# Row maxima from the start of three groups, lower operand strips copied mid-group, one projection moved into the next group

## The chip, the cores and the metric

The kernel runs on one core of a Trainium2 chip, as one program. The metric is the device time of one execution in microseconds (us). Before the change its median over three runs is 3999.77 us (3998.81 to 4001.02). One further execution was recorded by the hardware profiler; its rows are what is read here.

The engines: TensorE (PE in the profile; PEld is its weight load) multiplies, ScalarE (ACT) applies functions and copies, VectorE (DVE) does element-wise work and reductions, GpSimd (POOL) does masking and some element-wise work, SyncE (SP) only issues DMA transfers. Each engine runs its own list of instructions strictly in order and waits on semaphores.

## The reference

The program is one attention layer over 8 sequences of 1024 tokens, width 512, followed by a mixture-of-experts layer, each with a residual and a layer norm:

```python
q = split_heads(x @ Wq.T + bq); k = ...; v = ...          # 16 heads of 32
q_lr = einsum('bhtd,hdr->bhtr', q, Wq_lsr); k_lr = ...    # rank 32
scores = einsum('bhir,bhjr->bhij', q_lr, k_lr) / sqrt(32) # causal mask, softmax
y = einsum('bhij,bhjd->bhid', softmax(scores), v)
x = layernorm(x + y @ Wo.T + bo)
x = layernorm(x + experts(x))                             # 16 experts, top-k tokens each
```

The change touches the attention part alone. The softmax subtracts the true maximum of each query row, so every score is computed twice: once to find the row maxima, once, transposed, for the exponentials.

## The kernel before, in words

`build_attention` handles the 8 sequences (`b` in the code, batches) one after the other. The 16 heads form 4 groups of 4 heads. The work on one group is a **slot**; a batch is slots 0 to 3 and then a tail (output projection, layer norm, router, the next batch's `v`). The slots are software-pipelined two deep. In slot g the engines do, interleaved:

- **scores and exponentials of group g**: 12 steps k, four heads each. PE forms a 128 x (up to 512) block of transposed scores into one of three PSUM banks (L665), ACT takes the exponential into `probs` (L795). After the scores of step k come the `weigh` matmuls of step k-1 (L684): probabilities times `v` into `y_bank`, and times ones into `den_bank`.
- **row maxima of group g+1**: 48 score blocks, 12 for each head, into three shared PSUM banks (L622); DVE reduces each to a column of maxima (L851 where the causal mask is added, else L855). Then one transpose (`maxT`), and ACT and its DMA queue put minus the maxima into two rows of the `q_operands` of group g+1.
- **projections of group g+2**: four products of 12 matmuls (L653), each 512 columns: the lower and upper half of the tokens of q, and of k. ACT adds the bias and writes the high part into the tile `natural` (L734), DVE the low part (L842).

The order is written out by hand. `core_parts` lists 60 numbered **parts** of a slot: part 0 to 3 are the scores of step 0, and from there five parts a step, four heads' scores and then the `weigh` of the step before. So part 5k-1+h is the score (k,h), part 27 is (5,3), part 34 is (7,0), part 39 is (8,0). `MAX_AFTER[n]` says how many maxima follow part n, `PROJ_AFTER` after which parts the four projections stand, `INVERT_AFTER` where DVE takes reciprocals of softmax sums. All engines walk the same list.

**SP's list** is what the change and the steps of the prediction touch most. The matmuls of maxima and scores read their operands from `q_operands` and `k_operands`, two buffers, used by groups in turn. An operand holds three stacked 32-row **strips** of `natural` for each head. `strips(b, slot)` issues the copies for group slot+2: it waits until the last two projections of the slot have been drained (`await_parts`) and until all scores of the slot are done, since that group had the same buffer, and then issues 24 DMAs of 32 rows x 1024 columns (L441, L442), head by head. `load_w` (L427) then loads the 1 MB of projection weights for the *next* slot's projections into the single tile `wqk_group`; `load_x` (L422) loads the next batch's x into `natural`, after slot 1's strips and weights. In `run(b)` of SP all of these stand one behind the other:

```python
for slot in range(GROUPS - AHEAD):      # slots 0 and 1
    strips(b, slot)
    if more or slot + 1 < GROUPS - AHEAD:
        load_w((slot + AHEAD + 1) % GROUPS)
if more:
    load_x(b + 1, b * GROUPS + GROUPS)
    strips(b, GROUPS - 2)
```

The first projection of a slot waits on PE for `w_in`, the count of weight loads that have landed. In slot 2 ACT splits the new x into a high part (L709), between the exponentials of parts 34, 36, 39 and 41, and waits for `x_in` before the first of these. Group 2 of a batch is projected in its slot 0, group 3 in its slot 1; slots 2 and 3 project groups 0 and 1 of the next batch.

Of the kernel before, what the change touches and what calls it, by code (L numbers as in the profile page):

```python
# [15 lines left out]
P = 128  # L16
# [3 lines left out]
DH = 32  # L20
HG = P // DH
GROUPS = HEADS // HG
# [19 lines left out]
def raw(ap):  # L42

    return ap.bitcast(F32)
# [132 lines left out]
def max_steps():  # L177


    out = []  # L180
    for h in range(HG):
        out += [(h, it, it, 0, (it + 1) * P) for it in range(4)]
        out += [(h, it, it, 0, HALF) for it in range(4, TT)]
        out += [(h, it + 4, it, HALF, (it + 1) * P - HALF) for it in range(4, TT)]
    return out
# [8 lines left out]
MAX_AFTER = (0, 0, 0, 0, 0, 0, 0, 0, 0, 2, 2, 1, 1, 0, 3, 0, 0, 0, 3, 0,  # L194
             2, 0, 3, 1, 0, 0, 2, 0, 1, 2, 0, 1, 2, 1, 2, 0, 0, 2, 1, 1,
             0, 2, 2, 4, 1, 0, 1, 2, 1, 0, 1, 1, 0, 0, 0, 0, 0, 0, 0, 0)
PROJ_AFTER = (46, 47, 56, 57)
# [6 lines left out]
INVERT_AFTER = ((30, 42, 45, 45), (0, 4, 4, 5))  # L204
# [13 lines left out]
def plan_slot(g):  # L218


    order, done = [], 0
    for n, part in enumerate(core_parts()):
        if part[0] == "scores":
            order.append(("scores", g) + part[1:])
        else:
            order += [("values", g, part[1]), ("sums", g, part[1])]
        order += [("proj", g, i) for i, at in enumerate(PROJ_AFTER) if at == n]
        order += [("invert", g, 0, i) for i, at in enumerate(INVERT_AFTER[0]) if at == n]
        if g > 0:
            order += [("invert", g - 1, 1, i) for i, at in enumerate(INVERT_AFTER[1]) if at == n]  # L230
        order += [("max", g, i) for i in range(done, done + MAX_AFTER[n])]
        done += MAX_AFTER[n]
        if n == JOIN_AFTER:
            order.append(("maxT", g))
    assert done == len(max_steps())
    return order
# [20 lines left out]
def plan_lead():  # L257

    g, m = GROUPS - AHEAD, len(max_steps())
# [21 lines left out]
def build_attention(nc, w, x_dram, xT_dram, x1_dram, table, logits_dram, scratch, keep, NB):  # L281
    with ExitStack() as ctx:
# [44 lines left out]
        consts, strip_zero, strips_filled, own_zeros, ident_ready = sem("consts"), sem("strip_zero"), sem("strips_filled"), sem("own_zeros"), sem("ident_ready")  # L327
# [3 lines left out]
        sp_passed, pool_passed, dve_passed = sem("sp_passed"), sem("pool_passed"), sem("dve_passed")  # L331
        strips_sent = [sem(f"strips_sent{h}") for h in range(HG)]
# [12 lines left out]
        steps, maxes = attend_steps(), max_steps()  # L345
        NE, NM = len(steps), len(maxes)
# [55 lines left out]
        def await_parts(eng, passed, b, g, lead=False):  # L402

            _, at, off = scope(b, lead)
            for i in (2, 3):
                bank, turn = at[("proj", g, i)]
                plain(eng, bank_free[bank], off[bank] + turn + 1, passed)
# [9 lines left out]
        def _(sp):  # L417
            def load_x(b, n):

                for h in range(HG):  # L420
                    sp.wait_ge(strips_sent[h], n * STRIPS)
                sp.dma_start(nat[:], xT_dram.rearrange("(c p) t -> p c t", p=P)[:, :, bass.ds(b * T, T)]  # L422
                             ).then_inc(x_in, 16)
# [5 lines left out]
            def strips(b, slot, lead=False, heads=range(HG)):  # L429


                g = (slot + AHEAD) % GROUPS
                if 0 in heads:
                    await_parts(sp, sp_passed, b, slot, lead)
                    if not lead:
                        plain(sp, st_full, (b * GROUPS + slot + 1) * NE * HG, sp_passed)
                for h in heads:
                    src = slice(DH * h, DH * h + DH)
                    for s in range(3):
                        dst = slice(DH * s, DH * s + DH)  # L440
                        sp.dma_start(raw(q_ops[dst, g % 2, h, :]), nat[src, Q_STRIPS[s], :]).then_inc(strips_sent[h], 16)  # L441
                        sp.dma_start(raw(k_ops[dst, g % 2, h, :]), nat[src, 2 + K_STRIPS[s], :]).then_inc(strips_sent[h], 16)  # L442
# [56 lines left out]
        def _(pool):  # L499
# [10 lines left out]
                               pattern=[[-1, P]], channel_multiplier=1).then_inc(ident_ready, 1)  # L510
            pool.wait_ge(ident_ready, 1)
# [55 lines left out]
        def _(pe):  # L567
# [4 lines left out]
            def run(b, lead=False):  # L572
                order, at, off = scope(b, lead)
                nxt = 0 if lead else b * GROUPS + 1
                for item in order:
# [28 lines left out]
                    elif kind == "proj":  # L604
# [7 lines left out]
                        which, hh = i // 2, i % 2  # L612
# [3 lines left out]
                    elif kind == "max":  # L616
                        g, (h, _, it, k0, n) = item[1], maxes[item[2]]
                        if item[2] % 12 == 0:

                            pe.wait_ge(strips_sent[h], (1 if lead else nxt + g + 1) * STRIPS)  # L620
# [75 lines left out]
        def _(act):  # L696
            def run(b, lead=False):
                order, at, off = scope(b, lead)
                for item in order:
# [19 lines left out]
                    elif kind == "proj":  # L719
                        g, i = item[1], item[2]  # L720
                        which, hh = i // 2, i % 2
                        act.wait_ge(bank_full[bank], off[bank] + turn + 1)
                        if i == 0:
# [3 lines left out]
                            elif g == GROUPS - AHEAD:  # L727
                                act.wait_ge(x_split, 2 * (b + 2))
                            if not lead or g == GROUPS - 1:
# [81 lines left out]
        def _(dve):  # L811
            def run(b, lead=False):
                order, at, off = scope(b, lead)
                for item in order:
# [19 lines left out]
                    if kind == "proj":  # L834
                        g, i = item[1], item[2]
                        which, hh = i // 2, i % 2
# [9 lines left out]
                    elif kind == "max":  # L846
                        h, slot, it, k0, n = maxes[item[2]]
# [427 lines left out]
def build_experts(nc, w, table, list_dram, x1_dram, out_dram, NB):  # L1275
# [8 lines left out]
    with ExitStack() as ctx:  # L1284
# [39 lines left out]
        y_copied, out_ready, scattered, consts, zeroed = (sem("y_copied"), sem("out_ready"), sem("scattered"),  # L1324
                                                          sem("m_consts"), sem("m_zeroed"))
# [119 lines left out]
        def _(pool):  # L1445
            pool.memset(eps[:], EPS).then_inc(eps_ready, 1)
            pool.memset(ident[:], 0.0).then_inc(zeroed, 1)
            pool.wait_ge(zeroed, 1)
# [53 lines left out]
        def _(act):  # L1502
# [13 lines left out]
            act.wait_ge(consts, 1)  # L1516
# [190 lines left out]
        def _(pe):  # L1707
# [42 lines left out]
            pe.wait_ge(consts, 1)  # L1750
# [67 lines left out]
```

## Time and profile before

| | |
|---|---|
| median of three runs | 3999.77 us |
| profiled execution, its own time | 4006.51 us |
| its span, first to last instruction | 4004.8 us |
| busy share of the span: PE, DVE, ACT, POOL | 91%, 57%, 37%, 16% |
| attention slots and tails | about 147 to 2236 us of the span |

An engine's row in a timeline gives its start in us from the start of the span, how long it lasted, and how many instructions were merged into it; in brackets stands how long the engine sat idle before it and what ended that. Matmuls overlap, so the cost of one in a run is the distance from start to start, not its own length. "Busy" for PE includes matmuls that are stretched, so a PE that waits a little before each of several matmuls can still look busy.

### The profile page before, as it was taken

What the parts mean: (1) busy time and instruction counts of PE and PEld (TensorE: products, weight loads), DVE (VectorE), ACT (ScalarE), POOL (GpSimd) and SP (SyncE); (2) the same over time, 40 slices, a digit from 0 to 9 for tenths busy, and PEclk for the clock granted to TensorE, in tenths of its full rate; (3) what the DMA queues carried; (4) which work ended last, traced back from release to release, by engine and by line L of the source; (5) the groups of instructions that cost most, each with busy time, mean ns of one, the idle gap of its engine ahead of it and who ended that gap; (6) DMA issues with size and microseconds to landing.
All of it is one profiled execution on the core that took longest, in us unless ns stands there. A gap on an engine that the chain in (4) does not pass through costs nothing. (4 is left out here: it accounts for less than half of the span.)

```text
span 4004.8 us, 56465 instructions
## 1 busy us (share of the span) xinstructions
PE 3661.8 (91%) x20457; PEld 2508.7 (63%) x20457; DVE 2291.9 (57%) x5022; ACT 1476.8 (37%) x2763; POOL 658.8 (16%) x852
## 2 busy tenths in 40 slices
PE   4899999999999999999999716799999999999995
PEld 3555555555555555555555306688888888888884
DVE  2576665765665666656657376344544444445456
ACT  1243443443444434434434302333333333333335
POOL 2022121121121221211211200011111111111113
PEclk7999999999999999999999855899999999999997
DMA  5134233233433351433233200433444333334458
GB/s 164 43 106 133 60 96 117 50 105 101 107 81 88 88 143 49 107 106 74 82 101 75 75 0 6 145 117 121 124 128 123 119 117 116 121 117 128 123 167 307
DMA packets 188919, 423.54 MB, mean 106 GB/s; under 512 B 39840, under 2 KB 42912, under 8 KB 180512
## 3 DMA queue, kind: packets, MB, share of 16 engines
q1 hardware_dynamic: 162032, 367.97, 29.9%
q0 software_dynamic: 14400, 35.14, 4.4%
q10 hardware_dynamic: 12288, 17.83, 1.5%
q8 instruction: 118, 1.93, 0.2%
q14 instruction: 81, 0.66, 0.0%
HBM read 246.75 MB, written 72.38 MB: 80 GB/s over the span
## 5 line engine op out<-in xcount | busy, mean ns | idle before, releaser
L795 ACT ACTIVATE probs<-scores_t 128x512 f32<-128x512 f32 (+3 forms) x1536 | 662.3, 497 | 618.3 <-PE scores_t L665 564.9
L1717 PE MATMUL m_ps_h<-m_tokens_t,m_w_parts 128*128 128x512 f32 x3072 | 740.6, 391 | 1.6 <-DVE m_tokens_t L1599 1.6
L1717 PE MATMUL m_ps_y<-m_w_parts,m_hidden_parts 128*128 128x512 f32 x3072 | 737.4, 390 | 0.6
L1717 PEld LDWEIGHTS m_ps_y<-m_w_parts,m_hidden_parts 128*128 128x128 f32 x3072 | 575.4, 188 | 125.8 <-issue 6.2
L1717 PEld LDWEIGHTS m_ps_h<-m_tokens_t,m_w_parts 128*128 128x128 f32 x3072 | 576.1, 188 | 120.3 <-issue 2.0
L851 DVE CUSTOM_DVE_ANT_0 shared_banks<-shared_banks,mask_q_rows 128x128 f32<-128x128 f32 (+3 forms) x1024 | 478.9, 514 | 252.5 <-PE shared_banks L622 247.3
L622 PE MATMUL shared_banks<-k_operands,q_operands 96*128 96x512 f32 (+3 forms) x1536 | 501.9, 385 | 42.5 <-DVE max_slots L851 17.9
L665 PE MATMUL scores_t<-q_operands,k_operands 128*128 128x512 f32 (+3 forms) x1536 | 489.2, 376 | 35.1 <-ACT probs L795 27.0
L622 PEld LDWEIGHTS shared_banks<-k_operands,q_operands 96*128 96x128 f32 x1536 | 280.0, 191 | 302.1 <-issue 115.3
L1535 ACT ACTIVATE m_hidden<-m_ps_h,m_b 128x512 f32<-128x512 f32 x256 | 176.6, 690 | 792.1 <-PE m_ps_h L1717 779.0
L528 POOL TENSOR_SCALAR_AFFINE_SELECT probs<-probs 128x256 f32<-128x256 f32 x512 | 219.9, 432 | 1374.7 <-ACT probs L795 1373.9
L1626 DVE CAST m_hidden_parts<-m_hidden 128x512 fp32r<-128x512 f32 x256 | 112.6, 440 | 552.7 <-ACT m_hidden L1535 552.7
L665 PEld LDWEIGHTS scores_t<-q_operands,k_operands 128*128 128x128 f32 x1536 | 275.6, 191 | 205.2 <-ACT probs L795 100.9
L653 PE MATMUL shared_banks<-x_parts,wqk_group 128*128 128x512 f32 x1536 | 379.9, 399 | 18.9 <-DVE x_parts L911 18.2
L855 DVE TENSOR_REDUCE max_slots<-shared_banks 128x1 f32<-128x512 f32 x512 | 330.6, 682 | 71.2 <-PE shared_banks L622 71.2
L653 PEld LDWEIGHTS shared_banks<-x_parts,wqk_group 128*128 128x128 f32 x1536 | 286.3, 191 | 80.8 <-issue 19.0
L684 PE MATMUL y_bank<-probs,v_rows 128*32 128x512 f32 (+3 forms) x3072 | 333.7, 507 | 1.7 <-POOL probs L528 1.6
L684 PE MATMUL den_bank<-probs,ones_f 128*32 128x512 f32 (+3 forms) x3072 | 321.7, 491 | 0.0
L1474 POOL DMA_INDIRECT scratch_x<-m_out,m_idx x60 | 107.9, 1799 | 1071.8 <-DVE m_out L1653 1058.1
L653 PE MATMUL shared_banks<-wo_cols,y_cols 128*128 128x512 f32 x512 | 232.1, 599 | 0.4 <-ACT probs L766 0.4
L879 DVE RECIPROCAL denominators<-denominators 128x128 f32<-128x128 f32 x256 | 225.9, 922 | 1.1
L1591 DVE TENSOR_TENSOR m_w_parts<-m_w_raw,m_w_parts 128x1024 fp32r<-128x1024 f32 x128 | 156.4, 1223 | 99.3 <-ACT m_w_parts L1507 99.3
(218 smaller groups left out, 3211.9 us busy)
## 6 DMA issues: line engine op xcount, KB each, us to landing
m_w_raw<-in_w1T SPq DMA_DIRECT2D x64, 1024.0 KB, 5.2
m_w_raw<-in_w2T SPq DMA_DIRECT2D x64, 1024.0 KB, 7.5
q_operands<-natural SPq DMA_DIRECT2D x384, 128.0 KB, 2.5
k_operands<-natural SPq DMA_DIRECT2D x384, 128.0 KB, 2.5
wqk_group<-scratch_wqk SPq DMA_DIRECT2D x32, 1024.0 KB, 6.0
natural<-in_xT SPq DMA_DIRECT2D x8, 2048.0 KB, 9.5
x_residual<-in_x ACTq DMA_DIRECT2D x64, 256.0 KB, 2.9
scratch_x<-probs SPq DMA_DIRECT2D x64, 256.0 KB, 2.2
```

What stands on the lines that cost most here:

```text
L528: pool.affine_select(out=block, in_=block, compare_op=ALU.is_ge, fill=0.0, base=0, pattern=[[0, 2], [1, P]], channel_multiplier=-1).then_i ...
L622: pe.matmul(out[:, 0:n], q_ops[0:MAX_STRIP, buf, h, it * P:(it + 1) * P], k_ops[0:MAX_STRIP, buf, h, k0:k0 + n], start=True, stop=True).th ...
L653: mm = pe.matmul(out, a, c, start=(n == 0), stop=(n == len(pairs) - 1))
L665: pe.matmul(st[:, (HG * k + h) % SCORE_BANKS, c0:HALF], k_ops[:, buf, h, j * P:(j + 1) * P], q_ops[:, buf, h, hh * HALF + c0:(hh + 1) * HA ...
L684: mm = pe.matmul(bank[h * DH:(h + 1) * DH, c0:HALF], rows(h, j), probs[:, slot_of(k, h // 2), h % 2, c0:HALF], start=(j == 0), stop=(j == ...
L795: act.activation(probs[:, slot_of(k, h // 2), h % 2, c0:HALF], st[:, (HG * k + h) % SCORE_BANKS, c0:HALF], ACT.Exp, scale=SCALE).then_inc( ...
L851: dve.tensor_tensor_reduce(out=src[:, 0:n], in0=src[:, 0:n], in1=mask_q[:, HALF - n:HALF], scale=1.0, scalar=LOWEST, op0=ALU.add, op1=ALU.max,
L855: dve.tensor_reduce(mx[:, h, slot:slot + 1], src[:, 0:n], AX.X, ALU.max).then_inc(bank_free[bank], 1)
L879: dve.reciprocal(den[:, cols], den[:, cols]).then_inc(rden_ready, 1)
L1535: act.activation(h[:, f % 2, :], ps_h[:, f % 2, 0:CAP], ACT.Gelu, bias=b1[:, r, f:f + 1]).then_inc(gelu_done, 1)
L1591: dve.tensor_tensor(w1s[:, q, LO, n:n + 2, :], w1[:, q, n:n + 2, :], raw(w1s[:, q, HI, n:n + 2, :]), ALU.subtract).then_inc(w_lo, 1)
L1717: mm = pe.matmul(bank, a, b, start=(first and n == 0), stop=(final and n == len(pairs) - 1))
```

## The change

Four things change in slots 0 to 2; slot 3 and the tail keep the old tables.

1. **Maxima from the beginning.** Slots 0, 1 and 2 take a new table `MAX_EARLY`: maxima stand from part 0 on instead of from part 9. `max_steps(g)` orders them so that the 16 blocks of the lower half of the tokens (all heads) come first and the 32 of the upper half after. 16 stand in parts 0 to 18.
2. **Lower strips mid-group.** The projections become lower q, lower k, upper q, upper k, and in slots 0 and 1 the first two move from parts 46 and 47 to 27 and 42. `lower_strips` copies the lower 512 columns in the middle of the slot, 12 DMAs after each; `strips` then copies the upper 512 columns only, still with 24 DMAs. Slots 0 and 1 thus issue 48 copies of 32 x 512 instead of 24 of 32 x 1024. PE and ACT get waits on the new semaphores `lower_sent`.
3. **A held projection.** In slots 0 and 1 the fourth projection (upper k) leaves part 57 and stands in the next slot behind part 2, its third score.
4. **Reciprocals** of DVE are spread over parts 2, 6, 10, 14 instead of 0, 4, 4, 5. Two semaphores of set-up code are merged, which moves nothing.

The lists in which SP waits, copies and loads keep their sequence: strips, then weights, then x.

```diff
-MAX_AFTER = (0, 0, 0, 0, 0, 0, 0, 0, 0, 2, 2, 1, 1, 0, 3, 0, 0, 0, 3, 0,
...
-PROJ_AFTER = (46, 47, 56, 57)
+MAX_EARLY = (1, 1, 0, 2, 0, 2, 2, 1, 0, 0, 2, 1, 0, 0, 0, 3, 0, 0, 1, 1,
...
+MAX_AFTER = (MAX_EARLY,) * 3 + (MAX_LATE,)
+PROJ_AFTER = ((27, 42, 56, 57),) * HALVED + ((46, 47, 56, 57),) * 2
+LOWER_READ_AT = (3, 7)
+HELD = 2
+HELD_AFTER = 2
...
+        order += [("proj", g, i) for i, at in enumerate(PROJ_AFTER[g]) if at == n and not (i == 3 and g < HELD)]
+        if 0 < g <= HELD and n == HELD_AFTER:
+            order.append(("proj", g - 1, 3))
...
+            def lower_strips(b, slot):
+
+
+                g = (slot + AHEAD) % GROUPS
+                for i, (ops, order) in enumerate(((q_ops, Q_STRIPS), (k_ops, K_STRIPS))):
+                    await_parts(sp, sp_passed, b, slot, parts=(i,))
+                    plain(sp, st_full, ((b * GROUPS + slot) * NE + LOWER_READ_AT[i] + 1) * HG, sp_passed)
+                    for h in range(HG):
+                        src = slice(DH * h, DH * h + DH)
+                        for s in range(3):
+                            dst = slice(DH * s, DH * s + DH)
+                            sp.dma_start(raw(ops[dst, g % 2, h, 0:HALF]), nat[src, 2 * i + order[s], 0:HALF]
+                                         ).then_inc(lower_sent[h // 2], 16)
...
-                for slot in range(GROUPS - AHEAD):
-                    strips(b, slot)
+                for slot in range(HALVED):
+                    lower_strips(b, slot)
+                    strips(b, slot, first=HALF)
                     if more or slot + 1 < GROUPS - AHEAD:
                         load_w((slot + AHEAD + 1) % GROUPS)
```

**PE, from the end of slot 0 to the start of slot 1.** L653 (L689 in the changed kernel) is a projection, L665 (L701) a score, L622 (L658) a maximum, L684 (L720) `weigh`. Before:

```order
L653 MATMUL shared_banks<-x_parts,wqk_group 128x512 x12
L665 MATMUL scores_t<-q_operands,k_operands 128x128
L653 MATMUL shared_banks<-x_parts,wqk_group 128x512 x12
L684 MATMUL y_bank<-probs,v_rows 32x256 x4
L684 MATMUL den_bank<-probs,ones_f 32x256 x4
L684 MATMUL y_bank<-probs,v_rows 32x128 x4
L684 MATMUL den_bank<-probs,ones_f 32x128 x4
L665 MATMUL scores_t<-q_operands,k_operands 128x512 x4
L665 MATMUL scores_t<-q_operands,k_operands 128x384 x4
```

After, the same stretch:

```order
L689 MATMUL shared_banks<-x_parts,wqk_group 128x512 x12
L701 MATMUL scores_t<-q_operands,k_operands 128x128
L720 MATMUL y_bank<-probs,v_rows 32x256 x4
L720 MATMUL den_bank<-probs,ones_f 32x256 x4
L720 MATMUL y_bank<-probs,v_rows 32x128 x4
L720 MATMUL den_bank<-probs,ones_f 32x128 x4
L701 MATMUL scores_t<-q_operands,k_operands 128x512
L658 MATMUL shared_banks<-k_operands,q_operands 128x128
L701 MATMUL scores_t<-q_operands,k_operands 128x512
L658 MATMUL shared_banks<-k_operands,q_operands 128x256
L701 MATMUL scores_t<-q_operands,k_operands 128x512
L689 MATMUL shared_banks<-x_parts,wqk_group 128x512 x12
```

The second projection of the slot's end, the last reader of slot 0's weights, has moved behind the third score of slot 1, and maxima stand between the scores.

**PE, around part 27 (score (5,3)) of slot 1.** Before:

```order
L622 MATMUL shared_banks<-k_operands,q_operands 128x512
L665 MATMUL scores_t<-q_operands,k_operands 128x512 x3
L622 MATMUL shared_banks<-k_operands,q_operands 128x512 x2
L665 MATMUL scores_t<-q_operands,k_operands 128x512
L684 MATMUL y_bank<-probs,v_rows 32x512 x4
L684 MATMUL den_bank<-probs,ones_f 32x512 x4
```

After:

```order
L701 MATMUL scores_t<-q_operands,k_operands 128x512
L658 MATMUL shared_banks<-k_operands,q_operands 128x128
L658 MATMUL shared_banks<-k_operands,q_operands 128x256
L701 MATMUL scores_t<-q_operands,k_operands 128x512 x2
L658 MATMUL shared_banks<-k_operands,q_operands 128x384
L701 MATMUL scores_t<-q_operands,k_operands 128x512
L689 MATMUL shared_banks<-x_parts,wqk_group 128x512 x12
L658 MATMUL shared_banks<-k_operands,q_operands 128x512
L720 MATMUL y_bank<-probs,v_rows 32x512 x4
```

The slot's first projection, the first reader of the slot's own weights, now stands right behind score (5,3); before it stood 19 parts later.

**SP, where one slot's weight load meets the copies around it.** L441 and L442 (L473 and L475) are the strips, L458 the new lower strips, L427 (L445) the weights. Before:

```order
L442 DMA k_operands<-natural 32x1024
L427 DMA wqk_group<-scratch_wqk 128x2048
L441 DMA q_operands<-natural 32x1024
L442 DMA k_operands<-natural 32x1024
L441 DMA q_operands<-natural 32x1024
```

After:

```order
L475 DMA k_operands<-natural 32x1024
L445 DMA wqk_group<-scratch_wqk 128x2048
L458 DMA q_operands<-natural 32x512 x12
L458 DMA k_operands<-natural 32x512 x12
L473 DMA q_operands<-natural 32x512
L475 DMA k_operands<-natural 32x512
```

24 lower copies have come in ahead; the upper copies still number 24 in each slot, and the next weight load stands behind all of them, as before.

## Rows read from the trace of the kernel before

**Rows 1.** Waits of PE, 147 to 2236 us: us in total, times, longest.

```profile
PE scores_t L665 <- ACT probs L795: 27.0, 52, 2.4
...
PE shared_banks L622 <- DMA k_operands<-natural: 9.0, 22, 1.9
```

**Rows 2.** Timeline of PE, batch 1, end of slot 0 and slot 1.

```profile
463.22 2.96 PE L653 MATMUL shared_banks<-x_parts,wqk_group 128*128 128x512 f32 x12
466.01 0.22 PE L665 MATMUL scores_t<-q_operands,k_operands 128*128 128x128 f32 x1
466.07 2.96 PE L653 MATMUL shared_banks<-x_parts,wqk_group 128*128 128x512 f32 x12
...
470.40 0.96 PE L665 MATMUL scores_t<-q_operands,k_operands 128*128 128x512 f32 x3
...
473.90 1.06 PE L684 MATMUL y_bank<-probs,v_rows 128*32 128x512 f32 x8
...
486.14 0.86 PE L665 MATMUL scores_t<-q_operands,k_operands 128*128 128x512 f32 x3
486.84 0.63 PE L622 MATMUL shared_banks<-k_operands,q_operands 96*128 96x512 f32 x2
...
487.65 1.06 PE L684 MATMUL y_bank<-probs,v_rows 128*32 128x512 f32 x8
```

**Rows 3.** Timeline of SP's DMA issues, batch 1, slot 1.

```profile
470.71 0.51 SPq L441 DMA_DIRECT2D q_operands<-natural  x1
471.27 0.58 SPq L442 DMA_DIRECT2D k_operands<-natural  x1
...
485.86 0.58 SPq L427 DMA_DIRECT2D wqk_group<-scratch_wqk  x1
```

**Rows 4.** Weight loads L427, 150 to 2200 us: issue time in ns, landing time.

```profile
L427 SPq DMA_DIRECT2D wqk_group<-scratch_wqk x29: 434/582/2097, 215.7 to 2121.6; - x29
...
DMA to landing us min/median/max: 5.0/5.9/6.8
```

**Rows 5.** Issue time of three kinds of DMA, ns min/median/max, whole span.

```profile
L441 SPq DMA_DIRECT2D q_operands<-natural x384: 507/591/1954, 71.7 to 2172.9; - x192
L751 ACTq DMA_DIRECT2D q_operands<-minus_max x64: 510/603/747, 143.1 to 2199.4; - x64
L778 ACTq DMA_DIRECT2D x_residual<-in_x x64: 334/342/411, 338.0 to 2263.0; - x64
```

**Rows 6.** Sizes of the same DMAs: times issued, KB each, us to landing.

```profile
q_operands<-natural SPq DMA_DIRECT2D x384, 128.0 KB, 2.5
...
q_operands<-minus_max ACTq DMA_DIRECT2D x64, 16.0 KB, 2.2
```

**Rows 7.** Stretches: us, busy PE PEld DVE ACT POOL, PEclk, DMA share, GB/s.

```profile
142.71:147.30 4.59, 0.00 (x1) 0.00 (x1) 0.28 (x1) 0.05 (x1) 0.00 (x0) 0.50 0.96 212
147.30:152.95 5.65, 5.65 (x16) 2.66 (x20) 0.00 (x0) 3.72 (x8) 1.63 (x4) 0.50 0.34 142
531.83:535.24 3.41, 3.41 (x19) 1.30 (x12) 1.14 (x3) 0.28 (x1) 0.41 (x1) 0.50 0.94 209
```

**Rows 8.** Timeline of SP, batch 1: slot 2's copies and the x load.

```profile
522.77 0.51 SPq L441 DMA_DIRECT2D q_operands<-natural  x1
...
540.88 0.40 SPq L422 DMA_DIRECT2D natural<-in_xT  x1
```

**Rows 9.** Who waited for tile `natural`, whole span: us, times.

```profile
  ACT x_parts L709: 21.8, 7
```

**Rows 10.** Timeline of PE, batch 1: start of slot 2, a copy waited for, score (8,0).

```profile
522.46 0.96 PE L665 MATMUL scores_t<-q_operands,k_operands 128*128 128x512 f32 x3
...
529.59 0.47 PE L622 MATMUL shared_banks<-k_operands,q_operands 96*128 96x128 f32 x2 [1.40 <-DMA k_operands<-natural]
...
553.45 0.50 PE L665 MATMUL scores_t<-q_operands,k_operands 128*128 128x512 f32 x1 [0.48 <-ACT probs L795]
```

**Rows 11.** Timeline of SP's issues, batch 1 tail: four 8 KB stores in a row.

```profile
673.90 1.71 SPq L470 DMA_DIRECT2D scratch_logits<-logits_half  x4
```

More of the change, by code:

```diff
@@ L174, in attend_steps, with max_steps @@
     return [(hh, j, max(0, j * P - hh * HALF)) for hh in range(2) for j in range(4 * hh + 4)]
[L177 to L185, printed above, removed]
+def max_steps(g):
+    lower = [[(h, it, it, 0, (it + 1) * P) for it in range(4)] for h in range(HG)]
+    upper = [[(h, it, it, 0, HALF) for it in range(4, TT)] +
+             [(h, it + 4, it, HALF, (it + 1) * P - HALF) for it in range(4, TT)] for h in range(HG)]
+    if g < GROUPS - 1:
+        return sum(lower, []) + sum(upper, [])
+    return sum((lower[h] + upper[h] for h in range(HG)), [])
+N_MAX = 12 * HG
+LOWER_PIECES = 4 * HG
+HALVED = 2
 PROB_BUFS = 4
@@ L331, in build_attention @@
         sp_passed, pool_passed, dve_passed = sem("sp_passed"), sem("pool_passed"), sem("dve_passed")
+        lower_sent = [sem(f"lower_sent{r}") for r in range(2)]
         strips_sent = [sem(f"strips_sent{h}") for h in range(HG)]
@@ L344, in build_attention @@
         STRIPS = 16 * 2 * len(Q_STRIPS)
-        steps, maxes = attend_steps(), max_steps()
-        NE, NM = len(steps), len(maxes)
+        LOWER_STRIPS = STRIPS * HG // 2
+        steps, maxes = attend_steps(), [max_steps(g) for g in range(GROUPS)]
+        NE = len(steps)
         batch = plan_batch()
@@ L400, in seen_by, with await_parts @@
             return (last_seen if b == NB - 1 else batch_seen)[item]
-        def await_parts(eng, passed, b, g, lead=False):
+        def await_parts(eng, passed, b, g, lead=False, parts=(2, 3)):
             _, at, off = scope(b, lead)
-            for i in (2, 3):
+            for i in parts:
                 bank, turn = at[("proj", g, i)]
@@ L421, in load_x @@
                     sp.wait_ge(strips_sent[h], n * STRIPS)
+                for half in lower_sent:
+                    sp.wait_ge(half, n // GROUPS * HALVED * LOWER_STRIPS)
                 sp.dma_start(nat[:], xT_dram.rearrange("(c p) t -> p c t", p=P)[:, :, bass.ds(b * T, T)]
@@ L427, in load_w, with strips @@
                 sp.dma_start(raw(wqk[:]), scratch["wqk"][g].rearrange("p (k c n) -> p k c n", k=4, c=DC)).then_inc(w_in, 16)
-            def strips(b, slot, lead=False, heads=range(HG)):
+            def lower_strips(b, slot):
[9 more added lines that the diff above has]
+                                         ).then_inc(lower_sent[h // 2], 16)
+            def strips(b, slot, lead=False, heads=range(HG), first=0):
                 g = (slot + AHEAD) % GROUPS
@@ L611, in run @@
                                 pe.wait_ge(x_split, 2 * (b + 2))
-                        which, hh = i // 2, i % 2
+                        hh, which = i // 2, i % 2
                         mm = product(out, [(wqk[:, 2 * which + w, c, :], xs[:, a, c, hh * HALF:(hh + 1) * HALF])
@@ L616, in run @@
                     elif kind == "max":
-                        g, (h, _, it, k0, n) = item[1], maxes[item[2]]
-                        if item[2] % 12 == 0:
+                        g, (h, _, it, k0, n) = item[1], maxes[item[1]][item[2]]
+                        if it == 0 and not lead and 1 <= g <= HALVED and h % 2 == 0:
+                            pe.wait_ge(lower_sent[h // 2], (b * HALVED + g) * LOWER_STRIPS)
+                        if it == (4 if not lead and 1 <= g <= HALVED else 0):
                             pe.wait_ge(strips_sent[h], (1 if lead else nxt + g + 1) * STRIPS)
@@ L720, in run @@
                         g, i = item[1], item[2]
-                        which, hh = i // 2, i % 2
+                        hh, which = i // 2, i % 2
                         act.wait_ge(bank_full[bank], off[bank] + turn + 1)
@@ L728, in run @@
                                 act.wait_ge(x_split, 2 * (b + 2))
+                            if not lead and g > 0:
+                                for half in lower_sent:
+                                    act.wait_ge(half, (b * HALVED + min(g, HALVED)) * LOWER_STRIPS)
                             if not lead or g == GROUPS - 1:
@@ L835, in run @@
                         g, i = item[1], item[2]
-                        which, hh = i // 2, i % 2
+                        hh, which = i // 2, i % 2
                         n = 4 * (g - (GROUPS - AHEAD) if lead else b * GROUPS + g + AHEAD) + i
@@ L846, in run @@
                     elif kind == "max":
-                        h, slot, it, k0, n = maxes[item[2]]
+                        h, slot, it, k0, n = maxes[item[1]][item[2]]
                         dve.wait_ge(bank_full[bank], off[bank] + turn + 1)
```

45 lines of the change are left out of this document (24 added, 21 removed).

## The prediction

> **What bounds the kernel now.** I read the waits of TensorE (PE) first, over the attention part: the longest entry is 27.0 us for exponentials, and 9.0 us in 22 waits go to copies of strips not yet landed [rows 1]. Against 2089 us of attention that is little: PE is the bound, and a change there can win only where PE stands still or crawls. Then I read one ordinary slot on PE in order of time. Its eight first scores, from 470.40 to the `weigh` at 473.90, take 3.50 us; three scores of the same width later in the slot start 0.70 us apart in all (486.14 to 486.84), 0.233 each, so eight need 1.87. The other 1.6 us is PE waiting for ACT's exponentials with nothing else in its list [rows 2]. That, the mean strip wait of 0.4 us (9.0 by 22) and nothing more is what maxima at the beginning can fill. Third I read SP, because the change makes SP's list longer and moves a projection on which SP waits. There the strips of a slot are one unbroken row of 24 issues from 470.71, and the weight load for the slot's own projections follows at 485.86, 15.15 us after the first strip, 0.63 us each [rows 3]. It lands 5.9 us later in the median [rows 4]. Before, nobody noticed: those projections stood at part 46.
>
> **Slot 0, each batch.** The fourth projection leaves it: 2.8 us, the distance from 463.22 to 466.01 [rows 2]. The 9 maxima now in parts 0 to 7 cost what they cost later, but fill the 1.6 us. Together -4.4 us, eight times: -35.2 us. The 48 lower and upper copies instead of 24 hide on SP, which has nothing else to do in the middle of slot 0. The lower copies are needed first at part 0 of the next slot; 12 of them follow the projection at part 42 and need 2.8 + 1.7 (below) + 12 x 0.63 + 2.5 to land [rows 6] = 14.6 us. From 487.65 to the next slot at 522.46 [rows 2, 10] are 34.8 us, less four projections 23.6 for 32 parts, 0.74 each; the 17 parts and two projections from part 42 to the end thus take 18 us, and the copies come in time.
>
> **Slot 1, each batch.** The held projection comes in and slot 1's own goes out, which cancels; fill and strip wait bring -2.0 us. But now two moves meet. The held projection is the last reader of the old weights and the producer of the upper k, so all upper strips wait for it, and the weight load stands behind all of them. Counted from the slot's first score S: three scores (0.70) and two maxima (0.46, as 486.84 to the next step, two at 0.23 each) come first, so it starts at S + 1.2 and ends 2.96 us later at S + 4.1. From the end of such a projection to SP's first strip took 1.68 us (466.07 + 2.96 to 470.71 [rows 2, 3]), for ACT's and DVE's drain: S + 5.8. Then 24 issues, and here is the one size that the trace does not show: a strip of half the bytes. I take the 0.63 us of the whole one. The reason is a DMA of 16 KB, an eighth of a strip, between the same two kinds of places, tile to tile: its issue takes 510 ns at least and 603 in the median, the strips' 507 and 591, while a load from memory on that same queue takes 342 [rows 5, 6]. Size is not what sets it. So the weights are issued at S + 5.8 + 15.15 = S + 20.95 and land at S + 26.9. PE's first projection of slot 1 now stands behind score (5,3). Before, PE was through that score at 487.65, S + 17.25 [rows 2]. Less 1.8 us that is filled (in this slot the strip wait was 0.2), plus the held projection 2.8, plus 3 maxima more than before up to there (23 for 20, 0.7 us) it is S + 18.9. PE stands 8.0 us. ACT and DVE have nothing to do then that PE needs later, so it is a pure loss. What is queued behind the wait on PE is the whole rest of the slot; SP's lower strips, which need that projection, shift with it.
>
> To that comes the clock. After the 1.40 us wait [rows 10] PE ran 3.41 us at a granted clock of 0.50, the lower of its two levels (1.2 of 2.4 GHz), a loss of 1.7 us; around the 4.8 us of idle PE after 142.71 it was still at 0.50 for 5.65 us when work began again, a loss of 2.8 [rows 7]. I take 2.2. Slot 1: -2.0 + 8.0 + 2.2 = +8.2, eight times: +65.6 us.
>
> **Slot 2.** Its strips are held back in the same way: SP started them at 522.77, 0.3 us after the slot's first score at 522.46 [rows 8, 10], now at S + 5.8, so everything behind them on SP is 5.5 us later against the slot. The last there is the x load. It is already late: ACT idled 21.8 us in seven batches for it [rows 9], 3.1 each, and score (8,0) waited for ACT behind it, at 553.45 [rows 10]. PE's and ACT's own work up to there grows by 2.8 + 0.9 (four maxima more) - 2.0 = 1.7 us, less than 5.5, so x still ends last and (8,0) comes 5.5 us later. Behind it four maxima fewer remain, -0.9. The clock is low there before as after. +4.6 us in the seven batches that load an x: +32.2. In the last batch slot 2 only takes the held projection, 2.8 - 2.0 = +0.8.
>
> **Slot 3 and the rest** keep their lists; the moved reciprocals and the merged set-up semaphores I put at nothing, hidden under PE; were the reciprocals to delay maxima by the 0.2 us of a usual wait, 24 slots would make 5 us.
>
> **The sum.** -35.2 + 65.6 + 32.2 + 0.8 = +63 us on the profiled execution's 4006.5, so 4070 there; that execution is 6.7 us over the median of 3999.8, and on the median it makes **4063 us**.
>
> **Rivals.**
>
> *A. The forecast*: SP's 24 issues at 0.63 us starve PE. Chance 0.57, its own range 4040 to 4085 (weights landing after 5.0 to 6.8 us [rows 4] and 1.7 to 2.8 for the clock).
>
> *B. The issue is partly paced by what is in flight.* The second strip of a row followed the first after 0.56 us, not 0.63 [rows 3]. 24 x 0.56 = 13.4, 1.7 us sooner in 15 places: -26, **4037 us**. Chance 0.15.
>
> *C. The other side: bytes pace the strips, and halves go nearly twice as fast.* For it: during strips the 16 DMA engines are 0.94 busy at 209 GB/s [rows 7], which is about 128 KB in 0.63 us. Against it: the 16 KB row [rows 5]. Then the pace is that of the quickest row of issues SP shows, four in 1.71 us, 0.43 each [rows 11]: 24 take 10.3 us, 4.85 less. Slot 1 stalls 3.1 us with 1.7 for the clock (-5.4 each), slot 2 gets x 4.85 sooner: -43 and -34, in all -14, **3986 us**. With half of 0.63 it would be 7.6 less: no stall in slot 1 to speak of, slot 2 bound by its own work, -50, 3950. The place is the 24 upper copies, and it decides from 63 / 15 = 4.2 us saved, a pace of 0.46. Chance 0.18.
>
> The Trainium skill, page "SBUF — State Buffer", section "Door 1: The DMA port swizzle", says that a transfer's bandwidth depends on how many of the 16 SBUF ports its partitions reach, and that 32 partitions reach 8 of them at 27.2 GB/s each; as an estimate from that page a whole strip would take 0.60 us and a half 0.30. The trace agrees with the first figure, no run here shows the second; by that rule alone rival C holds.
>
> *D. The clock costs more.* If every stall of 8 us is followed by a loss in proportion to that of the 4.8 us one (4.6 for 2.2), and slot 2's longer wait brings 2.8 of its own: 8 x 2.4 + 7 x 2.8 = +39, **4102 us**. Chance 0.10. An early slot that DVE cannot follow (it has 9 maxima, a held projection's low part and reciprocals at once) points the same way, but in slots 1 and 2 it would vanish in the waits for weights and x.
>
> **Chances and range.** This kernel's measurement can tell 0.2%, 8 us, from no change. A, B and D are slower; of C about 0.13 falls below 3992 and 0.05 within 8 us of the old time, and 0.02 of B ends there too. Faster 0.13, same 0.07, slower 0.80. The range is 3975 to 4095: below it lies the fast end of C, above it most of D.
>
> **What would show it.** Right: a wait on PE before the L689 projection behind score (5,3) of slot 1 for the weight load, near 8 us, eight times; SP's 32 x 512 copies 0.6 us apart; ACT waiting for x some 4 us longer in seven slots; slot 0 shorter by 4 to 5 us; no strip wait left in slots 1 and 2. Wrong: half strips spaced 0.45 us or less, or a first projection of slot 1 that does not wait. The forecast fails if the upper copies are much faster than whole ones, or if PE reaches part 27 only after S + 25 for another reason.

## The result and the profile after

The changed kernel takes **4067.49 us** (median of four runs, 4067.28 to 4067.74), against 4000.39 for the kernel before in runs beside it: a ratio of 1.0167 [1.0152, 1.0182]. The forecast was 4063, inside 3975 to 4095. Its profiled execution has a span of 4065.7 us, 60.9 more than before; the medians differ by 67.1, since the profiled execution of the kernel before took 6 us more than its median. The lengths below are of the profiled executions.

The first thing to read is a length for each slot, from its first score (S, below) to the next slot's first score on PE, as means over the batches (us; slot 0 without the first batch, slot 2 without the last):

| | slot 0 | slot 1 | slot 2 | slot 2, last batch | slot 3 and tail |
|---|---|---|---|---|---|
| before | 51.55 | 52.52 | 59.14 | 44.26 | 108.96 |
| after | 47.77 | 61.29 | 61.43 | 46.84 | 108.89 |
| difference | -3.8 | +8.8 | +2.3 | +2.6 | -0.1 |
| predicted | -4.4 | +8.2 | +4.6 | +0.8 | 0 |

The first batch's slot 0 shrinks by as much, from 52.93 to 49.24. Times their counts (8, 8, 7, 1) the differences make -30 + 70 + 16 + 3 = +59 of the 60.9.

The waits of PE in the attention of the kernel after (147 to 2310 us), in us in total, times, longest (in this and later rows L689 is the projection, L701 the score, L658 the maximum, L720 `weigh`):

```profile
PE shared_banks L689 <- DMA wqk_group<-scratch_wqk: 43.9, 8, 6.2
PE scores_t L701 <- ACT probs L834: 25.8, 26, 3.9
PE shared_banks L658 <- DVE max_slots L890: 19.1, 30, 1.0
PE shared_banks L658 <- DVE natural L881: 9.3, 16, 0.6
PE y_bank L720 <- POOL probs L563: 9.0, 17, 1.6
...
PE shared_banks L658 <- DMA k_operands<-natural: 1.6, 7, 0.3
```

The first line is the forecast wait: a projection waits for its weights, eight times, once a batch. The strip wait of [rows 1] fell from 9.0 us to 1.6, all of it in slot 3, as meant. The wait for exponentials fell little in all, from 27.0 to 25.8: at score (8,0) of slot 2, behind x, it doubled from 9.8 to 19.5 in seven batches, and everywhere else it fell from 17.2 to 6.3. Lines three to five are 37 us in 63 small waits, for maxima, for the held projection's drain and for GpSimd's mask. The forecast's sum had none of them. The kernel before had waits for maxima too, which the prediction did not read, though they are more than the strips':

```profile
PE shared_banks L622 <- DVE max_slots L851: 17.7, 61, 2.7
```

But about half of these stood behind (8,0) in slot 2 (8.6 us in six). Now nearly all the waits on DVE stand at the start of slots 1 and 2, and those on GpSimd at the ends of slots 0 and 1, from which the held projection has gone. PE's timeline of batch 1's slot 1 shows both, and answers to [rows 2]:

```profile
473.94 0.42 PE L720 MATMUL y_bank<-probs,v_rows 128*32 128x128 f32 x8 [0.46 <-POOL probs L563]
...
474.52 0.50 PE L701 MATMUL scores_t<-q_operands,k_operands 128*128 128x512 f32 x1
...
475.56 2.90 PE L689 MATMUL shared_banks<-x_parts,wqk_group 128*128 128x512 f32 x12
...
480.03 0.33 PE L658 MATMUL shared_banks<-k_operands,q_operands 96*128 96x128 f32 x1 [0.58 <-DVE natural L881]
481.40 0.39 PE L658 MATMUL shared_banks<-k_operands,q_operands 96*128 96x256 f32 x1 [1.05 <-DVE max_slots L890]
...
495.26 0.49 PE L701 MATMUL scores_t<-q_operands,k_operands 128*128 128x512 f32 x1
500.71 4.37 PE L689 MATMUL shared_banks<-x_parts,wqk_group 128*128 128x512 f32 x12 [4.95 <-DMA wqk_group<-scratch_wqk]
```

The held projection starts at S + 1.04, forecast S + 1.2. PE is through (5,3), the last score before the weight wait, at 495.75, S + 21.2; the forecast had S + 18.9. In between stand the two early waits on DVE, 0.58 and 1.05 us, and a stretch at half clock. Stretches of the same slot (us, busy PE, PEld, DVE, ACT, POOL, PEclk, DMA share, GB/s):

```profile
483.19:486.60 3.41, 3.41 (x17) 0.65 (x10) 2.46 (x8) 0.31 (x1) 0.41 (x1) 0.50 0.48 112
...
500.25:503.67 3.42, 2.96 (x7) 2.44 (x8) 0.00 (x0) 0.00 (x0) 0.00 (x0) 0.50 0.02 5
```

PE ran at the lower of its two levels, 1.2 GHz, once behind the small waits and once behind the long one; in the other seven batches the second stretch was 6.8 us. SP's issues of the same slot answer to [rows 3]:

```profile
480.14 0.51 SPq L473 DMA_DIRECT2D q_operands<-natural  x1
480.70 0.58 SPq L475 DMA_DIRECT2D k_operands<-natural  x1
...
494.85 0.59 SPq L475 DMA_DIRECT2D k_operands<-natural  x1
495.48 0.58 SPq L445 DMA_DIRECT2D wqk_group<-scratch_wqk  x1
```

First strip at S + 5.6 (forecast 5.8), weights at S + 20.96 (forecast 20.95), 15.34 us for 24 half strips; over the eight batches the weights went out at S + 20.7 to 21.9. The lower strips (L458) are 32 x 512 in every slot that has them, and have the figures of the whole strips L441 in [rows 5], 507 and 591, ns at least, in the median and at most:

```profile
L458 SPq DMA_DIRECT2D q_operands<-natural x192: 507/591/1907, 168.0 to 2191.7; - x192
L458 SPq DMA_DIRECT2D k_operands<-natural x192: 507/591/1922, 183.6 to 2207.4; - x192
```

Half the bytes cost the same issue, 591 ns. In slot 2, score (8,0) behind ACT's split of x answers to the last of [rows 10], and the total of ACT's waits for x to [rows 9]:

```profile
  ACT x_parts L745: 32.8, 7
```

32.8 us for 21.8: 1.6 us a slot more, where the prediction's sign was some 4. ACT's first x instruction came at S + 33.2 in the mean, before at S + 28.0: 5.2 later, forecast 5.5. So ACT was itself 3.6 us later when it came to wait, forecast 1.7.

### The profile page after: what moved, and what is told of

Same layout as the page of the kernel before. It is cut to its first block and busy times, and to the rows that moved or that the text cites. A ratio compares the mean times of both kernels' runs of the same rounds, so it can differ in the third digit from the quotient of the medians.

```text
span 4065.7 us, 57039 instructions
## 1 busy us (share of the span) xinstructions
PE 3663.2 (90%) x20457; PEld 2520.6 (62%) x20457; DVE 2294.8 (56%) x5022; ACT 1469.9 (36%) x2763; POOL 662.3 (16%) x852
## 3 DMA queue, kind: packets, MB, share of 16 engines
q1 hardware_dynamic: 180464, 368.00, 29.5%
## 5 line engine op out<-in xcount | busy, mean ns | idle before, releaser
L658 PE MATMUL shared_banks<-k_operands,q_operands 96*128 96x512 f32 (+3 forms) x1536 | 517.0, 384 | 47.0 <-DVE max_slots L890 19.3
L701 PE MATMUL scores_t<-q_operands,k_operands 128*128 128x512 f32 (+3 forms) x1536 | 493.6, 371 | 31.8 <-ACT probs L834 25.8
L658 PEld LDWEIGHTS shared_banks<-k_operands,q_operands 96*128 96x128 f32 x1536 | 284.0, 195 | 290.6 <-issue 122.2
L689 PE MATMUL shared_banks<-x_parts,wqk_group 128*128 128x512 f32 x1536 | 396.2, 410 | 63.2 <-DMA wqk_group<-scratch_wqk 43.9
L701 PEld LDWEIGHTS scores_t<-q_operands,k_operands 128*128 128x128 f32 x1536 | 281.1, 193 | 180.2 <-issue 77.0
L689 PEld LDWEIGHTS shared_banks<-x_parts,wqk_group 128*128 128x128 f32 x1536 | 297.9, 198 | 131.2 <-issue 65.5
L720 PE MATMUL y_bank<-probs,v_rows 128*32 128x512 f32 (+3 forms) x3072 | 345.5, 523 | 9.0 <-POOL probs L563 9.0
L720 PE MATMUL den_bank<-probs,ones_f 128*32 128x512 f32 (+3 forms) x3072 | 325.6, 496 | 0.0
L918 DVE RECIPROCAL denominators<-denominators 128x128 f32<-128x128 f32 x256 | 235.3, 936 | 0.6
L689 PE MATMUL shared_banks<-wo_cols,y_cols 128*128 128x512 f32 x512 | 230.5, 596 | 0.4 <-ACT probs L805 0.4
```

What stands on the lines that cost most here:

```text
L658: pe.matmul(out[:, 0:n], q_ops[0:MAX_STRIP, buf, h, it * P:(it + 1) * P], k_ops[0:MAX_STRIP, buf, h, k0:k0 + n], start=True, stop=True).th ...
L689: mm = pe.matmul(out, a, c, start=(n == 0), stop=(n == len(pairs) - 1))
L701: pe.matmul(st[:, (HG * k + h) % SCORE_BANKS, c0:HALF], k_ops[:, buf, h, j * P:(j + 1) * P], q_ops[:, buf, h, hh * HALF + c0:(hh + 1) * HA ...
L720: mm = pe.matmul(bank[h * DH:(h + 1) * DH, c0:HALF], rows(h, j), probs[:, slot_of(k, h // 2), h % 2, c0:HALF], start=(j == 0), stop=(j == ...
L918: dve.reciprocal(den[:, cols], den[:, cols]).then_inc(rden_ready, 1)
```

## The experiments

Each starts from the changed kernel or from an earlier experiment. A comparison of slot lengths over all of them stands behind the fourth.

**e1: the weight load ahead of the upper strips.** SP waits for the last projections, as it did, and then issues the weights first:

```diff
-            def strips(b, slot, lead=False, heads=range(HG), first=0):
+            def strips(b, slot, lead=False, heads=range(HG), first=0, weights=None):
...
+                    if weights is not None:
+                        load_w(weights)
```

> The changed kernel, with SP's weight load issued as soon as the held projection is drained, ahead of the 24 upper strips instead of behind them; nothing else. Theory (the strips on SP hold the weights back): PE's 43.9 us of waits for the weights in slot 1 go to zero, and with them the 3.41 us at half clock behind each, 1.7 us times 8; 4067 - 44 - 14 = 4010 us. Slot 2 keeps its late x (still about 5 us later than before the change). Rival (slot 1 is long because DVE and ACT cannot follow the early maxima and the held projection; the weight wait only shows the slack that they left): the wait goes, others on DVE grow in its place, 4045 to 4065 us.

Measured: 3986.72 us (3983.84 to 3992.05), ratio to before 0.9968 [0.9956, 0.9981]. The changed kernel's loss is gone with one DMA moved ahead of 24. In its waits of PE the weights no longer appear, and the early waits are untouched:

```profile
PE shared_banks L659 <- DVE max_slots L891: 19.1, 30, 1.0
PE scores_t L702 <- ACT probs L835: 15.3, 29, 1.6
PE shared_banks L659 <- DVE natural L882: 10.1, 17, 0.8
PE y_bank L721 <- POOL probs L564: 9.8, 17, 1.6
```

That is 23 us less than the theory's 4010. Slot 1 is 7.6 us shorter than after, 61 us over eight: about the 58 expected, with the clock. What the expectation did not have is slot 2, 2.3 shorter in seven, 16 us (the spans differ by 75.4, the medians by 80.8, as e1's profiled execution is the longest of its six). In slot 2 x is issued at the same place but lands sooner, now that no weight load is issued just ahead of it; in the kernel before, where one is too, it took 9.7 us in the median. The landing time of the x load, after and then in e1:

```profile
DMA to landing us min/median/max: 9.4/9.9/11.2
```

```profile
DMA to landing us min/median/max: 7.2/7.4/8.8
```

**e2: no held projection.** The fourth projection goes back to its own slot; all else as after.

```diff
-HELD = 2
+HELD = 0
```

> The changed kernel with the fourth projection back at part 57 of its own slot (nothing held); the weight load stays behind the strips. Theory: SP's strips start about 0.3 us after the slot's first score again, the weights land at S + 20.7, PE reaches part 27 at about S + 16.5, so the weight wait stays, about 4 us eight times (34 us), since it is the early part 27 that meets the load; the x load is back at its old place, slot 2 shortens by 5 us, and the early DVE waits of slot 1 (1.6 us and their clock) go; about 4013 us. Rival (the hold alone is at fault): no weight wait, 3980 us or less.

Measured: 4017.34 us (4011.81 to 4020.45), ratio 1.0045 [1.0028, 1.0062]. The weight wait stays:

```profile
PE shared_banks L689 <- DMA wqk_group<-scratch_wqk: 44.8, 8, 6.0
PE scores_t L701 <- ACT probs L834: 23.5, 24, 3.9
...
PE shared_banks L658 <- DVE max_slots L890: 2.3, 14, 0.2
```

So it is not the hold that makes PE wait for weights. The load stands where it stood before the change (485.34 in batch 1, S + 15.7; before, S + 15.5 [rows 3]); what meets it is the first projection at part 27. Without the hold the weights go out 5.3 us sooner against the slot than in the changed kernel, and PE arrives 5.7 sooner (485.25), with neither the held projection nor the early waits before it. What the hold makes is the waits on DVE: 19.1 us in 30 became 2.3 in 14, all in slot 3.

**e3: both edits.**

> Both edits: weight load first, and nothing held. Theory: no weight wait, x as early as before the change, no early DVE wait behind a held projection; 4010 - 37 (x, 5.3 us in 7 batches) - 26 (slot 1's early waits and clock) + 22 (a projection more in slot 0, 2.8 us times 8, that PE hid nowhere) = about 3970 us, under the kernel before (4000). Rival (the early maxima win nothing): 4000 us.

Measured: 3940.01 us (3939.50 to 3942.26), ratio 0.9855 [0.9838, 0.9871], faster than both kernels and the fastest version found. It is 30 us below the expectation, which started from e1's expected 4010 instead of its 3987; that is 23 of them. The waits of PE that are left:

```profile
PE scores_t L702 <- ACT probs L835: 17.2, 29, 1.8
PE scores_t L702 <- DMA q_operands<-minus_max: 4.9, 1, 4.9
PE shared_banks L690 <- DVE x_parts L862: 2.9, 4, 0.7
PE shared_banks L659 <- DVE max_slots L891: 2.3, 14, 0.2
```

Slot 1 of batch 1, all of it, runs at the upper level:

```profile
461.07:511.31 50.24, 49.88 (x342) 29.05 (x338) 36.08 (x98) 24.20 (x55) 8.92 (x18) 1.00 0.34 85
```

**e4: are the early waits DVE's reciprocals?** From e1, with the reciprocals that stand at parts 2, 6, 10, 14 moved behind the held projection's drain:

```diff
-INVERT_AFTER = ((((30, 36, 42, 45), (2, 6, 10, 14)),) * 3 + (((30, 42, 45, 45), (0, 4, 4, 5)),))
+INVERT_AFTER = ((((30, 36, 42, 45), (8, 10, 13, 17)),) * 3 + (((30, 42, 45, 45), (0, 4, 4, 5)),))
```

> As e1_weights_first, and the four reciprocals at a slot's beginning in slots 0 to 2 at parts 8, 10, 13, 17 instead of 2, 6, 10, 14, so that none stands between the held projection's drain on DVE and the next maxima. Theory (DVE's reciprocal of 0.87 us is part of the 1.6 us that PE waits for banks behind the held projection): slot 1 shorter by 0.9 us, and by 1.7 more if the half-clock stretch behind it goes too; 8 times, so 7 to 21 us under e1; slot 2 ends on x and does not move. Rival (the way of the projection through ACT and DVE makes the wait): no change from e1.

Measured: 3986.74 us (3981.74 to 3989.04), no different from e1's 3986.72, as the rival had it. But the waits did shift:

```profile
PE scores_t L702 <- ACT probs L835: 27.7, 28, 4.0
PE shared_banks L659 <- DVE natural L882: 14.7, 22, 1.6
...
PE shared_banks L659 <- DVE max_slots L891: 5.6, 30, 0.2
```

So most of the waits for maxima, 13.5 us, were the reciprocals'; those for the held projection's drain stay. Slot 1 is 1.0 shorter: PE is through (5,3) 1.8 sooner, but then waits 5.4 us in six batches for DVE's drain (`natural`). In slot 2 (8,0) stands behind x, at S + 33.0 in both, and PE that comes there sooner only waits longer, 19.9 us for 5.9 in seven batches. A gain ahead of a later bound is given back at it. Behind the longer wait PE ran 6.3 us a batch at half clock, in e1 3.4, and slot 2 is 0.7 longer in all.

The slot lengths of all runs with these two edits, in us, as in the table above, and when ACT starts on x in slot 2 (mean, after S); "slot 2, last" is that of the last batch, which loads no x:

| | slot 0 | slot 1 | slot 2 | slot 2, last | x |
|---|---|---|---|---|---|
| before | 51.55 | 52.52 | 59.14 | 44.26 | 28.0 |
| after | 47.77 | 61.29 | 61.43 | 46.84 | 33.2 |
| e1, weights first | 47.82 | 53.65 | 59.10 | 47.23 | 31.4 |
| e2, not held | 49.97 | 58.03 | 55.62 | 41.96 | 27.7 |
| e3, both | 49.96 | 50.33 | 54.00 | 42.15 | 26.3 |
| e5, held once | 47.83 | 55.70 | 54.15 | 42.57 | 26.6 |

Going from e3 back to the changed kernel in two steps takes each slot apart. From e3 to e1 (the hold) slot 0 gains 2.1, slot 1 loses 3.3, slot 2 loses 5.1, and its x comes 5.1 later. From e1 to after (the weights behind the strips) slot 1 loses 7.6 and slot 2 loses 2.3. What is left of the change with the weights first, e3 against before, wins 1.6, 2.2 and 5.1; of the last, 1.6 come with the weights' move (e2 to e3). In the last batch the hold costs slot 2 as much, 5.1, without any x: the held projection (2.7 us) and the early waits with their clock are enough for it. In the other batches the late x would hold (8,0) by itself too, as e4 shows; the two overlap.

**e5: held once.** From e1, so that only slot 1 takes a held projection:

```diff
-HELD = 2
+HELD = 1
```

> As e1_weights_first, but only slot 0's fourth projection is held (HELD = 1): slot 1 receives it and keeps its own at part 57, slot 2 receives none. Question: what the hold costs apart from the weights, by the late x in slot 2 or by the early waits of the slot that receives a projection. Theory: both. Slot 2 goes back to the 54 us of e3_both, since x is early again; slot 1 is e1's 53.7 plus a projection, 56.5; slot 0 stays at 47.8; 158.3 us for the three against 160.6 in e1 and 154.2 in e3, times 8: about 3968 us. If the late x is all of it, slot 1 loses nothing by receiving a projection and the time falls to e3's 3940; if the early waits are all of it, slot 2 stays near 59 - 2.8 = 56 us and the time is about 3985.

Measured: 3965.82 us (3962.92 to 3969.70), ratio 0.9914 [0.9896, 0.9931], where two causes were expected to put it. Slot 2 is e3's to 0.15 us, and slots 0 and 1 together (103.5) are 3.2 longer than e3's (100.3): 8 x 3.2 = 26 us, the whole distance to e3. Slot 2 is rid of the late x and of the early waits at once, so e5 does not divide its loss between them. With the hold the waits on DVE at the start of slot 1 come back, and those on GpSimd at the end of slot 0:

```profile
PE shared_banks L659 <- DVE max_slots L891: 10.7, 22, 1.0
PE y_bank L721 <- POOL probs L564: 6.3, 9, 2.4
PE shared_banks L659 <- DVE natural L882: 4.7, 8, 0.6
```

**e6: the x step later.** In e3 ACT still waits 20.9 us for x in seven batches. From e3, ACT's split moves five parts, one score step, later, and what follows it too:

```diff
-PROJ_AFTER = ((27, 42, 56, 57),) * HALVED + ((46, 47, 56, 57),) * 2
+PROJ_AFTER = ((27, 42, 56, 57),) * HALVED + ((51, 52, 56, 57), (46, 47, 56, 57))
...
-X_HI_AT = ((7, 0), (7, 2), (8, 0), (8, 2))
+X_HI_AT = ((8, 0), (8, 2), (9, 0), (9, 2))
...
-X_LO_AT = 6
-X_LO_DVE_AT = (8, 3)
+X_LO_AT = 7
+X_LO_DVE_AT = (9, 3)
```

> As e3_both, with the split of the new x one score step later in slot 2: ACT's parts of it behind scores (8,0), (8,2), (9,0), (9,2), POOL's and DVE's a step later, and slot 2's first two projections at parts 51 and 52 instead of 46 and 47, behind it. Theory (slot 2 ends on the landing of x): in e3_both ACT still idles 20.9 us for x in seven batches, 3 us each, and slot 2 takes 54.0 us where slot 1 takes 50.2; a step is about 4 us, so that wait goes: 3 us times 7, 3919 us. Rival (slot 2 is long because ACT and DVE have 4 and 3 us more work there): no change from e3_both, 3940 us.

Measured: 3961.35 us (3958.09 to 3964.75), 21 slower than e3; neither expectation held. The wait for x is gone (0.2 us), and (8,0) comes at S + 26.6, 1.3 sooner; but slot 2 grew to 57.05. What took the place of the wait, on PE, then DVE, then GpSimd (POOL) in batch 1:

```profile
553.91 1.11 PE L659 MATMUL shared_banks<-k_operands,q_operands 96*128 96x384 f32 x2 [4.29 <-DVE max_slots L895]
...
548.25 5.00 DVE L862 TENSOR_TENSOR x_parts<-natural,x_parts 128x1024 fp32r<-128x1024 f32 x2
...
546.50 5.67 POOL L555 TENSOR_TENSOR x_parts<-natural,x_parts 128x1024 fp32r<-128x1024 f32 x2
```

DVE and GpSimd now subtract at the same time, and maxima stand behind DVE's 5.00 us: 28.3 us of waits in seven batches. e6 moved the projections as well; what that alone does was not run.

**e7: the two subtractions apart.** DVE takes the first two chunks, GpSimd the last two:

```diff
-X_LO_AT = 7
-X_LO_DVE_AT = (9, 3)
+X_LO_AT = 8
+X_LO_DVE_AT = (9, 0)
...
-                for c in range(X_LO_POOL):
+                for c in range(DC - X_LO_POOL, DC):
...
-                        for c in range(X_LO_POOL, DC):
+                        for c in range(DC - X_LO_POOL):
```

> e6 with the low parts of x shared out the other way: DVE now subtracts the first two chunks, from part (9,0) on, while GpSimd is idle, and GpSimd the last two after part (9,3), while DVE is back at the maxima. Theory (in e6 both engines did their subtractions at the same time and slowed each other down: 5.00 us for DVE's two and 5.67 for GpSimd's two, against 2.97 and 4.70 in e3_both where DVE's came mostly later; the rest of e6's loss, the 4.29 us wait of a maximum and 4 us of half clock behind it, comes from that): DVE's two subtractions take about 3.0 us and GpSimd's 4.7, the wait of a maximum before the last projections falls from 4.3 to under 1 us, slot 2 falls from 57.1 to 51 to 53 us, which is 28 to 43 us in seven batches: 3918 to 3933 us, below e3_both's 3940. Rival (the step is simply too late in the slot: DVE has 3 us of other work at a place where PE needs a maximum each 0.7 us, whatever GpSimd does): the wait stays at 2 to 4 us and slot 2 at 55 to 57: 3948 to 3961 us.

Measured: 3972.10 us (3971.52 to 3972.81), 11 more than e6: both times missed. The part on durations held, and more: DVE's two took 2.35 us in batch 1. The same three engines:

```profile
556.81 4.76 PE L690 MATMUL shared_banks<-x_parts,wqk_group 128*128 128x512 f32 x12 [3.79 <-POOL x_parts L555]
...
547.13 2.35 DVE L862 TENSOR_TENSOR x_parts<-natural,x_parts 128x1024 fp32r<-128x1024 f32 x2
...
550.43 1.26 POOL L573 TENSOR_TENSOR y_cols<-y_cols,denominators 128x512 f32<-128x512 f32 x1 [0.68 <-DVE denominators L919]
...
552.02 4.65 POOL L555 TENSOR_TENSOR x_parts<-natural,x_parts 128x1024 fp32r<-128x1024 f32 x2
```

The wait for maxima fell to 10.0 us in 14, but GpSimd, which gets through its mask and the `y_cols` product first, starts at 552.02, though ACT has its first chunk ready at 548.1, and the projections wait 25.6 us in seven for it. The expectation gave GpSimd's list no thought. Slot 2 is 58.71. That this step can be placed better than in e3 stays unshown.

## Why the prediction was right, step by step

- **The mechanism of the forecast held**: half strips as slow as whole ones, hence weights at S + 20.95 (measured 20.96), hence PE without work behind (5,3), eight times. e1 shows that it decides the sign: without it the change is 0.3% faster than before. Rival B's 0.56 us pace and rival C's 0.43 both fell to the pace of 0.63 us, rival D's price of the clock (4.6 us in slot 1) to the 2.1 below. The price came from the row of the 16 KB copy [rows 5], not from the bandwidth in [rows 7]. By the rule of the Trainium skill, page "SBUF — State Buffer", section "Door 1: The DMA port swizzle", half strips would, as an estimate, have come 0.30 us apart; the trace does not agree.
- **Slot 1: the sum was right, its terms were not.** Of +8.2 forecast and +8.8 measured, the fill is -2.2 (forecast -2.0, e3 against before). The weight wait was sized at 8.0 and 2.2 for the clock, together 10.2; it measured 43.9 by 8 = 5.5 on PE, and 7.6 with what hangs on it (after against e1), so about 2.1 for the clock. The failing step is "S + 18.9": PE was through part 27 only at S + 21.2, because the start of the slot, costed as a pure gain, has new waits and a stretch of half clock. That term, +3.3 (e1 against e3), was missing: in e1 1.6 us of waits on DVE and 3.41 us at half clock in seven of eight batches. The weights also landed 0.7 us sooner behind their issue than the 5.9 taken (5.2 in batch 1). In this slot the errors cancel for a reason: the slot's second half starts when the weights land, and what PE loses before that it does not wait.
- **Slot 2: the x delay was right (5.2 for 5.5), what is left behind it was not.** (8,0) came 5.2 us later, at S + 34.8 for 29.6, but from there to the slot's end took 26.6 us for 29.5. The forecast took 0.9 off for four maxima fewer; 2.9 went. The rest is nearly all in waits of the kernel before: behind (8,0) PE waited 8.6 us for maxima and 6.3 for exponentials in seven batches, after it 1.7 for exponentials alone, 1.9 us a batch less. The prediction counted waits for exponentials and for strips as fillable and "nothing more"; it had left out the 17.7 us for maxima.
- **Slot 2 of the last batch** was mis-sized the same way: +2.6 for +0.8. e3's is 2.1 below before, as forecast (2.0); the hold then costs 5.1 (e1 against e3), not 2.8, for the same reason as in slot 1.
- **Slot 0**: -3.8 for -4.4. The held projection's departure is worth 2.1 there (e3 against e1), not 2.8, and the fill 1.6, as forecast.
- **The early slot on DVE** was the weak place. The prediction put the moved reciprocals at nothing; e4 shows that they make most of the waits for maxima, but moving them later wins nothing. Only under rival D did it name an early slot that DVE cannot follow, and it let that vanish in the later waits. In slot 1 that is what happened; e5 shows what it costs once nothing later covers it: 3.2 us for each held projection.
- **How near the sum came is in part luck.** On the profile +63 was forecast and +60.9 measured, but slot 2 came out 2.3 us shorter than forecast in seven batches, -16, which slots 0 and 1 mostly make up with 0.6 us more than forecast, each in eight batches, and the last slot 2 with 1.8. The range that goes with rival A is wider than its two spreads: 8 times 1.4 down and 1.5 up give about 4052 to 4075, and 4067 lies in that too.

## What to carry to other kernels

Count DMAs, not bytes, where one queue issues many small copies in a row: here halving the size and doubling the number doubled the time, and what stands last in that queue pays for all of them. When work is pulled forward, pull its inputs forward too: here one load moved ahead of 24 copies turned 1.7% slower into 0.3% faster, and giving up the held projection as well made it 1.4% faster than before. Before filling a stall, ask which later wait the time will be given back to, and walk through the list of every engine that the moved step touches.

## What the runs showed of the hardware

- The pace of tile-to-tile copies of 32 rows was the same at 64 and at 128 KB: 591 ns for an issue in the median, and 24 in 15.34 and in 15.15 us. With the halves the 16 DMA engines were 0.48 busy at 112 GB/s (483.19 to 486.60), with the whole ones 0.94 at 209 [rows 7].
- DVE and GpSimd subtracting from SBUF at once slow each other: for two chunks each 5.00 and 5.67 us together (e6), 2.35 and 4.65 apart (e7). From the first start to the last end, 546.50 to 553.25, it took 6.75 us, near the 7.0 of one after the other. The Trainium skill, page "SBUF — State Buffer", section "Who interferes with whom", says that a DVE instruction with two inputs in SBUF and a GpSimd instruction that reads SBUF contend, and that the second one blocks; the trace agrees in that the two together took nearly as long as one after the other.
- Waits of 0.46, 0.58 and 1.05 us were followed by 3.41 us at a granted clock of 0.50 (483.19 to 486.60): several short waits can be followed by half clock as one long wait is. So it was in slot 1 of all eight batches; in e3, without these waits, slot 1 was at 1.00 in every batch.
